# A decoder layer on one core: the cross-attention mask as one more row of the contraction

### Which function is being tuned?

```python
x = _layernorm(x + _L0_attn_ref(x, ...))
x = _layernorm(x + _L0_xattn_ref(x, ctx_1024, ctx_1024, mask, ...))
x = _layernorm(x + _L0_ffn_ref(x, ...))

# inside _L0_xattn_ref; Q is (2, 16, 1024, 32), K and V are (2, 16, 2048, 32)
scores = jnp.einsum('bhqd,bhkd->bhqk', Q, K) / jnp.sqrt(jnp.float32(D))
scores = jnp.where(mask == 1, jnp.float32(-1000000000.0), scores)
attn = jax.nn.softmax(scores, axis=-1)
out = jnp.einsum('bhqk,bhkd->bhqd', attn, V)

# the mask of the inputs: the first lenS2 keys of a batch are 1 for every query, the rest 0
mask = jnp.where(jnp.broadcast_to(_validS2[:, None, None, :], (2, 1, 1024, 2048)), 1, 0)
```

### Which lines change?

The scan counts, for each key, the queries that see it: VectorE adds up the 128 x 512 pieces (64 instructions, 32 for each batch), and a job `GC` of 16 one-column matmuls for each batch sums over the partitions. A batch takes the general path unless all its queries agree on each key and one group of 256 holds all visible keys. From the counts VectorE makes a row of 0 or -2^100 for each key; it goes through DRAM into row 96 of the key stack of the cross units (0 in the self units), and row 96 of the query stack is 1. The query's maximum moves to row 97. Max matmuls of the cross units contract over 97 rows, score matmuls over 98. The mask tiles, their loads, GpSimd's part, the transposes (`MT`), the second matmul of a score tile and the masked form of the maximum are gone.

```diff
-    put(8, 2, 0, ("GR", 0))
+    put(4, 2, 0, ("GC", 0))
+    put(8, 2, 0, ("GC", 1))
+    put(8, 4, 0, ("GR", 0))
...
-    for n, (u, c) in enumerate(((13, 5), (13, 7), (14, 5), (14, 7), (15, 1), (15, 2), (15, 3), (15, 4))):
-        put(u, c, 0, ("MT", n // 4, n // 2 % 2, n % 2))
...
+                sp.dma_start(kst32[R:R + 1, k * S:(k + 1) * S].rearrange("o (h t) -> o h t", h=4),
+                             mask_sc[b:b + 1, ds(group[b] * GK, GK)].rearrange("o (h t) -> o h t", h=1).broadcast_to([1, 4, GK])).then_inc(s[f"k_ld{k}"], 16)
...
+                    for b in range(B):
+                        sp.dma_start(mask_sc[b:b + 1, :].rearrange("o (c p) -> (o p) c", p=P), key_mask[:, b, :].bitcast(F32),
+                                     allow_slow_non_contiguous=True).then_inc(s["km_st"], 16)
...
-                        sp.dma_start(mst[:, j % 2, :, :], mask[b * S + j * 2 * P:b * S + (j + 1) * 2 * P, ds(group[b] * GK, GK)]
-                                     .rearrange("(i p) k -> p i k", p=P)).then_inc(s[f"ms{j % 2}"], 16)
...
-                nc.gpsimd.tensor_scalar(mask0[b][:, 2 * j:2 * j + 2, :], mst[:, j % 2, :, :], 1.0, MASKED, ALU.is_equal, ALU.mult).then_inc(s["m_eq"], 1)
...
-            def mask_sums(n):
-                i, quarter = n // 4, n % 4
-                act.wait_ge(s[f"mi_in{n % 4}"], 16 * (n // 4 + 1))
-                for g in range(2):
-                    if n:
-                        act.wait_ge(s["m_scan"], 2 * n + g - 2)
-                    nc.scalar.activation(junk[(2 * n + g) % 3], mask_i[:, n % 4, g * GK:(g + 1) * GK], ACT.Square, bias=minus1[:, 0:1],
-                                         accum_out=grp[:, i, 2 * quarter + g:2 * quarter + g + 1]).then_inc(s["m_scan"], 1)
...
-                        last = mm(ps[:, bank, i * GK:(i + 1) * GK], qst[0:R, u % 3, h, (2 * f + i) * P:(2 * f + i + 1) * P],
-                                  kst[0:R, k * S + h * GK:k * S + (h + 1) * GK], start=(i == 0), stop=True, skip_group_check=True)
+                        last = mm(ps[:, bank, i * GK:(i + 1) * GK], qst[0:R + 1, u % 3, h, (2 * f + i) * P:(2 * f + i + 1) * P],
+                                  kst[0:R + 1, k * S + h * GK:k * S + (h + 1) * GK], start=(i == 0), stop=True, skip_group_check=True)
...
-                if u < 16:
-                    mm(ps[:, bank, :], kst[0:R + 1, k * S + c * P:k * S + (c + 1) * P], qst[0:R + 1, u % 3, h, :], start=True, stop=True)\
-                        .then_inc(s["sc"], 1)
-                else:
-                    col = k * S + h * GK + c * P
-                    mm(ps[:, bank, :], kst[0:R + 1, col:col + P], qst[0:R + 1, u % 3, h, :], start=True, stop=True)
-                    half = u // 4 % 2 * 512
-                    mm(ps[:, bank, :], identb[:, :], maskT[u // 8 - 2][:, c, half:half + 512], start=False, stop=True, skip_group_check=True)\
-                        .then_inc(s["sc"], 1)
+                col = k * S + (c * P if u < 16 else h * GK + c * P)
+                mm(ps[:, bank, :], kst[0:R + 2, col:col + P], qst[0:R + 2, u % 3, h, :], start=True, stop=True).then_inc(s["sc"], 1)
...
-                    for i in range(4):
-                        last = mm(ps[:, bank, i * P:(i + 1) * P], mask0[b][:, 4 * half + i, c * P:(c + 1) * P], identb[:, :], start=True, stop=True)
...
+                elif kind == "GC":
+                    pe.wait_ge(s["m_scan"], 32 * job[1] + 32)
+                    for c in range(SK // P):
+                        last = mm(ps[:, bank, c:c + 1], seen[:, job[1], c * P:(c + 1) * P], ones_b[:, :], start=True, stop=True)
...
-                    for i in range(2):
-                        last = nc.vector.tensor_tensor_reduce(out=ps[:, bank, i * GK:(i + 1) * GK], in0=ps[:, bank, i * GK:(i + 1) * GK],
-                                                              in1=mask0[u // 8 - 2][:, u // 4 % 2 * 4 + n % 2 * 2 + i, :], scale=1.0, scalar=LOWEST,
-                                                              op0=ALU.add, op1=ALU.max, accum_out=m_part[:, 2 * n + i, 0:1])
...
+                    nc.vector.reduce_max(m_part[:, 2 * n:2 * n + 2, 0], ps[:, bank, :].rearrange("p (i k) -> p i k", i=2), AX.X).then_inc(s["a_red"], 1)
...
+                elif job[0] == "GC":
+                    b = job[1]
+                    count = ps[:, BANK_M, 0:SK // P]
+                    dve.wait_ge(s["mi_mm"], JOB[job] + 1)
+                    flag(nc.vector.tensor_scalar(found[:, 0, b, :], count, 0.5, None, ALU.is_gt))
+                    nc.vector.scalar_tensor_tensor(out=found[:, 1, b, :], in0=count, scalar=S - 0.5, in1=found[:, 0, b, :],
+                                                   op0=ALU.is_gt, op1=ALU.not_equal).then_inc(s["found_ok"], 1)
+                    nc.vector.tensor_scalar(key_mask[:, b, :], count, 0.5, MASKED, ALU.is_lt, ALU.mult).then_inc(s["mi_free"], 1)
...
+            def mask_zeros(n):
+
+                i, quarter = n // 4, n % 4
+                b, cols = i // 8, slice(quarter * 512, quarter * 512 + 512)
+                dve.wait_ge(s[f"mi_in{n % 4}"], 16 * (n // 4 + 1))
+                if i % 8 == 0:
+                    nc.vector.tensor_scalar(seen[:, b, cols], mask_i[:, n % 4, :], 1.0, None, ALU.not_equal).then_inc(s["m_scan"], 1)
+                else:
+                    dve.wait_ge(s["m_scan"], n - 3)
+                    nc.vector.scalar_tensor_tensor(out=seen[:, b, cols], in0=mask_i[:, n % 4, :], scalar=1.0, in1=seen[:, b, cols],
+                                                   op0=ALU.not_equal, op1=ALU.add).then_inc(s["m_scan"], 1)
...
+            nc.vector.memset(qst[R:R + 1, :, :, :].bitcast(F32), 1.0).then_inc(s["q_ones"], 1)
...
+                if n < 64:
+                    mask_zeros(n)
```

More of the change, by code:

```diff
@@ L152, in keys_loaded @@
 def keys_loaded(k, n):
-    return 48 * n + 48 + (48 if k == 0 else 0)
+    return (48, 96, 160, 224)[n] + (48 if k == 0 else 0)
 def job_bank(m):
@@ L235, in decoder_layer @@
         eb_sc = dram("eb_sc", (2 * E, D))
+        mask_sc = dram("mask_sc", (B, SK))
         xkd_sc = dram("xkd_sc", (NG * H * R, GK))
@@ L254, in decoder_layer @@
         cx = mb.rearrange("p (k b t) -> p k b t", k=KC, b=B)
-        mask0 = [v[:, 0:1024].bitcast(BF16).rearrange("p (i k) -> p i k", i=8) for v in (ma, mb)]
-        maskT = [v[:, 1024:2048].bitcast(BF16).rearrange("p (c q) -> p c q", c=2) for v in (ma, mb)]
+        seen = mb.bitcast(BF16).rearrange("p (b k) -> p b k", b=B)
         atta = sb("atta", [P, 2048 + 8 * 512])
@@ L270, in decoder_layer @@
         piece = pc[:, :].rearrange("p (r k n) -> p r k n", r=2, k=KC)
-        mst = pc[:, :].bitcast(I32).rearrange("p (r i k) -> p r i k", r=2, i=2)
         column = pc[:, 0:P]
-        junk = [pc[:, 544 + n * 128:672 + n * 128].bitcast(BF16) for n in range(3)]
         dcomp, rcomp = sb("dcomp", [P, 16]), sb("rcomp", [P, 16])
@@ L283, in decoder_layer @@
         ident, ones, earlier = sb("ident", [P, P]), sb("ones", [P, P]), sb("earlier", [P, P])
-        neg_ident, identb = sb("neg_ident", [P, P], BF16), sb("identb", [P, P], BF16)
+        neg_ident, ones_b = sb("neg_ident", [P, P], BF16), sb("ones_b", [P, 1], BF16)
         minus1, eps_s, unused = sb("minus1", [P, 1]), sb("eps_s", [P, 1]), sb("unused", [P, 1])
         iota8, iota8_m = sb("iota8", [P, E]), sb("iota8_m", [P, E])
[L287 to L290, removed]
+        key_mask = sb("key_mask", [P, B, SK // P], F32R)
+        found = sb("found", [P, 2, B, SK // P])
+        flags = sb("flags", [1, 2, B, NG])
         fl = sb("fl", [1, 8, NG])
@@ L337, in decoder_layer @@
             mi_mm mi_free j_hi st0 st1 st2 st3 st4 st5 st6 st7 k_ld0 k_ld1 k_ld2 k_ld3 q_ld0 q_ld1 q_ld2 q0_h0 q0_h1 q0_h2 q0_h3 table
-            a_mm a_red a_half afin mrow sc exp pv dadd den oev lev
+            a_mm a_red afin mrow sc exp pv dadd den oev lev
             dn_st dc_ld rc rc_st bc_ld rdir att_ok
             xl0 xl1 xl2 xl3 o_xb o_add o_st o_ag o_sd o_rs o_y xst0 xst1 xst2 xst3 tr_ok
-            mi_in0 mi_in1 mi_in2 mi_in3 m_scan grp_ok flag tbl_ok cx_in pc0 pc1 ms0 ms1 m_eq
+            mi_in0 mi_in1 mi_in2 mi_in3 m_scan found_ok km_st q_ones flag tbl_ok cx_in pc0 pc1
             tr1_ok ro_ok dq0 dq1 dq_ld0 dq_ld1 dx dx_in0 dx_in1 dx_in2 dx_in3 passed
@@ L436, in load_mask @@
                 if n >= 4:
-                    sp.wait_ge(s["m_scan"], 2 * (n - 4) + 2)
+                    sp.wait_ge(s["m_scan"], n - 3)
                 sp.dma_start(mask_i[:, n % 4, :], mask[i * P:(i + 1) * P, quarter * 512:(quarter + 1) * 512]).then_inc(s[f"mi_in{n % 4}"], 16)
@@ L571, in general_loads @@
                                 sp.wait_ge(chain, n0 + 5 + 8 * D_MAX + 2)
-                                sp.dma_start(d_q[96:97, :, :].rearrange("o h (i t) -> o (h i) t", t=P).bitcast(F32), d_row.bitcast(F32)).then_inc(ld, 16)
+                                sp.dma_start(d_q[97:98, :, :].rearrange("o h (i t) -> o (h i) t", t=P).bitcast(F32), d_row.bitcast(F32)).then_inc(ld, 16)
```

(67 more changed lines are left out.)

30 lines of the change are left out of this document (removed).

### What does the profiler show before the change?

One profiled execution on the slowest core, in us unless ns is written; L12 is line 12 of the kernel. 1 busy time (PEld: TensorE's weight loads), 2 busy tenths in 40 slices (PEclk: granted clock), 3 DMA queues, 4 the chain that ended last, 5 costly groups with the idle time before them and its releaser, 6 DMA issues.

```text
span 1191.2 us, 15733 instructions
## 1 busy us (share of the span) xinstructions
PE 1063.3 (89%) x4893; PEld 522.2 (44%) x4914; DVE 647.0 (54%) x1496; ACT 557.4 (47%) x1162; POOL 592.3 (50%) x487
## 2 busy tenths in 40 slices
PE   7989999999999899999989998879698898576996
PEld 4744444444444344444634434434345353344442
DVE  1776666655447755455445406664665674543544
ACT  1028777766658445444345565443344453310211
POOL 3006566665456556445397666362536263601442
PEclk9989999999999999999999999998799999876998
DMA  6883334351553211443151333224744231231331
GB/s 208 252 277 90 105 112 127 121 167 53 173 169 106 74 54 43 140 154 110 53 148 37 105 110 94 64 68 122 215 109 127 63 89 28 80 143 53 102 103 61
DMA packets 84852, 134.29 MB, mean 113 GB/s; under 512 B 15090, under 2 KB 28018, under 8 KB 84762
## 3 DMA queue, kind: packets, MB, share of 16 engines
q1 hardware_dynamic: 75404, 114.47, 32.3%
q0 software_dynamic: 3488, 10.03, 2.6%
q10 hardware_dynamic: 5872, 8.72, 2.1%
HBM read 88.21 MB, written 44.58 MB: 111 GB/s over the span
## 4 chain that ended last, share of the span: by engine, by line
PE 71%; DVE 10%; POOL 7%; issue 6%; ACT 2%; DMA 2%; ACTq 0%; POOLq 0%; SPq 0%; DVEq 0%
PE ps L1171 11%; PE ps L1073 10%; PE ps L1113 10%; PE ps L1203 8%; PE ps L1091 8%; PE ps L1347 6%; POOL area L764 5%; PE ps L1126 5%; DVE m_part L1373 2%; DVE dn L1477 2%; PE ps L1078 2%; DVE ps L1378 1%; PE ps L1186 1%; PE ps L1095 1%; PE ps L1167 1%
## 5 line engine op out<-in xcount | busy, mean ns | idle before, releaser
L764 POOL TENSOR_TENSOR area<-area 128x512 f32<-128x512 f32 x316 | 394.3, 1279 | 321.7 <-PE ps L1113 319.9
L917 ACT ACTIVATE area<-ps 128x512 f32<-128x512 f32 x640 | 345.6, 600 | 213.9 <-PE ps L1091 139.8
L1373 DVE TENSOR_REDUCE m_part<-ps 128x1 f32<-128x512 f32 x512 | 323.5, 682 | 97.7 <-PE ps L1073 96.7
L1073 PE MATMUL ps<-kst,qst 96*128 96x512 f32 x512 | 237.0, 474 | 30.0 <-DVE m_part L1373 29.5
L1091 PE MATMUL ps<-qst,kst 97*128 97x512 f32 x512 | 189.0, 412 | 1.9 <-ACT area L917 1.4
L1113 PE MATMUL ps<-area,vall 128*32 128x512 f32 x1280 | 173.7, 615 | 0.0
L1073 PEld LDWEIGHTS ps<-kst,qst 96*128 96x128 f32 x512 | 98.4, 193 | 165.2 <-DVE m_part L1373 81.6
L1378 DVE CUSTOM_DVE_ANT_0 ps<-ps,area 128x256 f32<-128x256 f32 x256 | 99.9, 455 | 40.5 <-PE ps L1078 40.4
L1091 PEld LDWEIGHTS ps<-qst,kst 97*128 97x128 f32 x512 | 98.6, 195 | 41.1 <-ACT area L917 18.8
L1078 PE MATMUL ps<-kst,qst 96*128 96x256 f32 x256 | 75.6, 379 | 33.9 <-DVE m_part L1378 17.3
L758 POOL TENSOR_TENSOR atta<-atta,dn 128x512 f32<-128x512 f32 x17 | 21.6, 1271 | 154.6 <-DVE dn L1477 154.6
(11 more groups left out here) (168 smaller groups left out, 1054.6 us busy)
## 6 DMA issues: line engine op xcount, KB each, us to landing
q_sc<-area SPq DMA_DIRECT2D x93, 256.0 KB, 2.5
qst<-q_sc SPq DMA_DIRECT2D x93, 256.0 KB, 4.2
area<-mask_dram SPq DMA_DIRECT2D x64, 256.0 KB, 3.1
xty<-xT_dram SPq DMA_DIRECT2D x4, 1024.0 KB, 7.7
xres<-x_dram SPq DMA_DIRECT2D x16, 256.0 KB, 4.8
x_sc<-xres SPq DMA_DIRECT2D x16, 256.0 KB, 2.1
xres<-x_sc SPq DMA_DIRECT2D x16, 256.0 KB, 3.1
area<-ew_dram ACTq DMA_DIRECT2D x4, 1024.0 KB, 7.9
```

Of the source, the lines that this page charges most:

```text
L764: nc.gpsimd.tensor_tensor(probs[slot(2 * q)][:, h, :], probs[slot(2 * q)][:, h, :], probs[1][:, h, :], ALU.add).then_inc(s["dadd"], 1)
L917: nc.scalar.activation(probs[slot(n)][:, h, :], ps[:, (4 * n + h) % 3, :], ACT.Exp, scale=SCALE).then_inc(s["exp"], 1)
L1073: last = mm(ps[:, bank, :], qst[0:R, u % 3, h, i * P:(i + 1) * P], kst[0:R, k * S + half * 512:k * S + half * 512 + 512], start=True, stop ...
L1373: nc.vector.reduce_max(m_part[:, n // 2, n % 2:n % 2 + 1], ps[:, bank, :], AX.X).then_inc(s["a_red"], 1)
```

### What were the times without the change?

| | |
|---|---|
| median of 3 runs | 1192.04 us (1190.35 to 1193.96) |
| profiled execution, own time | 1193.14 us |
| its span | 1191.2 us |
| TensorE matmuls | 1063.3 us busy, 89% |
| VectorE | 647.0 us, 54% |
| GpSimd | 592.3 us, 50% |
| ScalarE | 557.4 us, 47% |

### Faster or slower?

The edit saved 0.54% of the run time.

| | before | after |
|---|---|---|
| median of 19 runs, us | 1193.50 (1187.68 to 1198.28) | 1187.54 (1181.11 to 1192.25) |
| ratio, 95% interval | | 0.9946 (0.9929 to 0.9962) |
| span of the profiled execution, us | 1191.2 | 1184.0 |
| busy us: TensorE, VectorE, GpSimd, ScalarE | 1063.3, 647.0, 592.3, 557.4 | 1044.0, 680.4, 593.7, 489.1 |

The kernel became faster by 0.54%: 6.4 us by the ratio, 6.0 us between the medians. 1169 us was forecast.

A forecast was written before the change was run, and what follows sets the result against it. The prediction took TensorE as the busy engine, held up in the cross-attention mainly by VectorE and short chains through maxima, DMA and softmax. Its terms, 30 + 3 - 10 = 23 us less, gave 1169 us, range 1148 to 1187.

The forecast's parts named there:

- 30 of its 33 us of gain: Cross-attention: about 30 us estimated from removed mask matmuls and cheaper maxima; transposed mask jobs save some 3 us more.
- Together 48 us at most. I count about 30 of it.: Cross-attention: matmul time and waits for maxima cap the gain at 48 us; per-unit chains and surfacing hidden work leave 30.
- the 31 us of the matmuls that are gone: Cross-attention, TensorE: 128 removed mask matmuls, each holding it about 0.24 us, about 31 us in all.
- the 17.3 us that TensorE had waited for the maxima: Cross-attention: TensorE waited 17.3 us for the masked maxima, and most of that should go.
- 49 us less: Cross-attention, VectorE: masked maxima fall from 136 us to 87 us as 128 plain reductions of 682 ns.
- Scans and counts were charged 10 us: Self-attention: 64 VectorE scans, 48 us, charged 8 us; counts, the row's way through DRAM and initial fill 2 us.
- The transposed mask jobs: Dropping the transposed mask jobs saves some 3 us more, an estimate.
- The side that the forecast named against itself: Self-attention: VectorE's 48 us fully ahead of next maxima, only about 35 us back: near 1205 us; slower given 0.07.

### Why the prediction came out too high on the gain

**The main cause.** The changed kernel is 0.54% faster (1193.5 to 1187.5 us by medians, ratio 0.9946, 95% interval 0.9929 to 0.9962), and little of that comes from where the forecast looked for it. The forecast took 30 of its 33 us of gain out of the cross-attention, from 128 matmuls and cheaper maxima that are gone. That stage became 3.6 us shorter, 269.3 to 265.7 us between the transposes of the maxima of its first and its last unit, and the same code took up to 268.4 us in other traces. The largest gain of the change is elsewhere: GpSimd no longer makes the mask tiles late in the self-attention. With those eight instructions put back alone the kernel took 10 us more, uncertain by 3, and the stretch that holds seven of them went from 37.4 back to 43.8 us, its length before. Against it stand the new scans on VectorE: cut to almost nothing, they gave 5 us back, uncertain by 4.

**The direction came out right by a gain that was not in the sum.** The forecast credited GpSimd's eight instructions with nothing. With them put back alone the kernel took 1198.0 us, 0.33% more than the kernel before in the same session (ratio 1.0033, 1.0016 to 1.0051): what the forecast did count came to a loss.

**One step failed:** "Together 48 us at most. I count about 30 of it." The 48 are the 31 us of the matmuls that are gone and the 17.3 us that TensorE had waited for the maxima. Neither came off the end.

- *TensorE's time in the cross stage was taken as time of the end.* The price was about right, 0.24 us for each matmul, 29 us for the 120 between the two transposes. But TensorE's busy time fell by 15.3 us only, since the remaining matmuls ran at a lower mean clock, and its idle time rose from 40.6 to 52.3 us. With a matmul put back behind each of the 128 scores TensorE worked 13 us more and idled 15 us less, and the stage took 263.6 us, not 29 us more; the whole kernel took 5 us more, uncertain by 3.
- *The waits for the maxima did not go.* From 715 to 1025 us they were 17.3 us before the change and 20.8 us after it. The maxima had also been priced too high. The forecast added 256 means of the custom maximum and its accumulator read to 136 us of VectorE, and so expected 49 us less. In the timeline each instruction starts while the accumulator of the one ahead is read, 0.38 us after that one's start, and the line was busy 103.0 us; the new reductions take 81.9 us. 21 us were freed. Even these bought next to nothing: with the old form put back alone VectorE was busy 19.6 us longer in the cross stage and the stage took 265.0 us.

**What does set the cross stage's length,** in part, is VectorE's other work, not the price of the maxima. With the reciprocals of the softmax sums replaced by a cheap multiplication, VectorE had 25.6 us less to do and the stage became 12.4 us shorter, 253.3 us, half of it less idle time of TensorE and half matmuls at a higher clock. About the same amount of VectorE time put back in the maxima themselves cost nothing. Why the reciprocals matter is shown in part only. TensorE waits for maxima that stand behind layer norm and two reciprocals, and these waits fell from 20.8 to 9.6 us; but they also fell to 12.3 us with the matmuls put back, where the stage became only 2.1 us shorter. GpSimd's multiplication waits for the reciprocals as well, and layer norm for GpSimd. What bounds the other 253 us was not separated; after this edit the waits for the row of maxima, which goes through DMA, are the largest at 12.0 us.

**The clock.** TensorE's granted clock has two levels here, 2.4 and 1.2 GHz, and the mean of 0.89 against 0.94 means 0.11 x 265.7 = 29 us of full-clock time withheld instead of 16 us. In the Trainium skill, "TensorE: Matmul & The Clock Gate", Part 1, the lower level is the default and activity releases it; the traces agree, since the mean rose to 0.95 with the matmuls put back and to 0.93 with matmuls of zeros in TensorE's idle time. Its Terms section prices the throttle at the time spent in it times the share of the clock withheld, an estimate of 13 us more here. The runs do not show that as a cost of the end: at the higher clock the stage took 263.6 and 265.4 us, and with the maxima in their old form, the same matmuls and a mean of 0.87, it took 265.0 us. The first two kernels also had more matmuls to do, so a price of the clock that these took up is not excluded.

**The other terms.** Scans and counts were charged 10 us; the trace shows 5.8 us over their stretch, 489.0 to 494.8 us. With short scans the whole kernel took 5 us less and that stretch 491.7 us, so by these single traces about half of the 5.8 us is not the scans' length. The transposed mask jobs were credited with 3 us; 3.5 us were won in the stretch where they had stood, behind the one with GpSimd's instructions; no run tested them alone. GpSimd's eight instructions, 1.92 us each, had stood in an engine that had no gap there. The side that the forecast named against itself, 48 us of scans in front of the maxima, did not come.

**The sum by the trace:** 1.1 us won before the steps, 5.8 lost in the stretch of the scans, 6.5 won where GpSimd's instructions had stood, 3.5 up to the cross stage, 3.6 in it, 1.6 lost behind it: 7.3 us, beside the 7.2 us between the spans of the two profiled executions. The runs with one part put back have each an uncertainty of some 3 us and need not add up.

### What carries over to other kernels?

Time freed on the busiest engine comes off the end only where it does not turn into waiting: look at what the other engines do ahead of what it waits for, and price that by a run that takes it away. Before adding up means of short instructions, look at their starts in the timeline, or at the busy time of the line; where records overlap, the sum of durations is too high. And look for a stretch in which an engine that is idle on average has no gap at all: there a few instructions taken away can be worth more than a hundred on the busy engine (here 6.4 us for eight on GpSimd, against nothing that could be told from noise for 128 matmuls in the stage that held them).

### What was not expected of the hardware?

The scans took 684 ns at the median, but 924 ns in the mean, and one 3.84 us. Some of the long ones stand beside GpSimd's sums. The timeline after (VectorE and GpSimd):

```profile
125.80 3.77 POOL L758 TENSOR_TENSOR area<-area 128x512 f32<-128x512 f32 x3
...
128.31 1.80 DVE L1446 SCALAR_TENSOR_TENSOR area<-area 128x512 bf16<-128x512 int32 x1
...
132.52 0.68 DVE L1446 SCALAR_TENSOR_TENSOR area<-area 128x512 bf16<-128x512 int32 x1
```

The scan that starts while GpSimd adds ends 0.54 us after the last of its sums (130.11 against 129.57 us); the one that starts with GpSimd idle takes 0.68 us. It goes both ways: the mean of GpSimd's sums was 1279 ns before, 1319 ns with the scans, and 1280 ns with the scans cut short. In the Trainium skill, "SBUF — State Buffer", section "SBUF: two separate sides", VectorE instructions with two SBUF inputs and GpSimd instructions that read SBUF take a shared pair of ports in turn, each for its whole length; these lines agree. Nothing here shows how much of what the scans cost is that.
